# Head-minor order of Q and K, three intermediates kept in PSUM, and the sums moved ahead of the transposes

**Trace summary.** How to read it: one execution, slowest core, us unless ns; L and a number is a source line. 1 busy time by engine, 2 the same in 40 slices (tenths; PEclk the granted TensorE clock), 3 DMA queues, 4 the chain that set the end, 5 groups by cost and what they waited for, 6 DMA issues and landing times.

```text
span 1974.0 us, 19106 instructions
## 1 busy us (share of the span) xinstructions
PE 1549.1 (78%) x6368; PEld 993.3 (50%) x6368; DVE 1016.0 (51%) x1359; ACT 517.5 (26%) x731; POOL 589.2 (30%) x248
## 2 busy tenths in 40 slices
PE   7786886868878687786877868788687887877878
PEld 5543465444654346544455444555345544455534
DVE  6355653465435554355542655426455365643663
ACT  3232321422213222132222222223222232222223
POOL 4033430333304233043330433304223043231431
PEclk9888898889978899788988889888789898898878
DMA  5352223432224322333223331232312334123230
GB/s 178 112 166 84 82 77 87 121 95 76 79 84 115 96 75 81 89 108 105 65 90 99 89 113 57 92 101 85 111 59 89 99 90 138 38 91 96 65 127 22
DMA packets 92098, 183.91 MB, mean 93 GB/s; under 512 B 9447, under 2 KB 9703, under 8 KB 89692
## 3 DMA queue, kind: packets, MB, share of 16 engines
q1 hardware_dynamic: 92040, 183.27, 31.6%
HBM read 122.38 MB, written 60.87 MB: 93 GB/s over the span
## 4 chain that ended last, share of the span: by engine, by line
PE 45%; DMA 19%; DVE 13%; issue 11%; ACT 5%; POOL 4%; SPq 2%; DVEq 0%; ACTq 0%; POOLq 0%
DMA qk_rows<-qk_lo 15%; PE gb L394 8%; PE sc L562 7%; PE gb L395 6%; PE gb L396 6%; PE pv L602 6%; DVE mx L1039 5%; PE sc L549 4%; DMA qst<-qk_rows 4%; ACT probs L762 3%; PE ms L620 2%; DVE xres L1004 2%; PE pv L572 2%; POOL probs L891 2%; POOL wblk L875 1%
## 5 line engine op out<-in xcount | busy, mean ns | idle before, releaser
L891 POOL TENSOR_TENSOR probs<-probs 128x2048 f32<-128x2048 f32 x80 | 372.6, 4665 | 777.1 <-PE pv L602 776.9
L1039 DVE TENSOR_REDUCE mx<-sc 128x2 f32<-128x1024 f32 x256 | 312.0, 1219 | 160.2 <-PE sc L549 158.2
L762 ACT ACTIVATE probs<-sc 128x1024 f32<-128x1024 f32 x256 | 248.4, 1022 | 341.5 <-PE ms L620 233.5
L549 PE MATMUL sc<-kst,qst 97*128 97x512 f32 x512 | 202.4, 481 | 120.1 <-DVE mx L1039 93.4
L562 PE MATMUL sc<-qst,kst 101*128 101x512 f32 x512 | 197.2, 487 | 81.0 <-DVE qst L1071 41.3
L562 PEld LDWEIGHTS sc<-qst,kst 101*128 101x128 f32 x512 | 94.8, 219 | 222.8 <-ACT probs L762 153.3
L1045 DVE SCALAR_TENSOR_TENSOR rows<-mx,nself 128x2 fp32r<-128x2 f32 x256 | 198.3, 775 | 12.2
L549 PEld LDWEIGHTS sc<-kst,qst 97*128 97x128 f32 x512 | 98.1, 218 | 200.4 <-DVE mx L1039 134.8
L875 POOL TENSOR_TENSOR wblk<-raw,wblk 128x512 fp32r<-128x512 f32 x92 | 121.7, 1330 | 181.5 <-ACT wblk L711 180.9
L888 POOL TENSOR_TENSOR qk_lo<-q_f,q_hi 128x512 fp32r<-128x512 f32 x32 | 42.1, 1316 | 382.5 <-ACT q_hi L721 369.7
L394 PE MATMUL gb<-ts_s,wk_s 128*128 128x512 f32 x128 | 65.0, 508 | 109.1 <-DVE qk_lo L1022 109.1
(11 more groups left out here) (138 smaller groups left out, 2666.8 us busy)
## 6 DMA issues: line engine op xcount, KB each, us to landing
kst<-qk_rows SPq DMA_DIRECT2D x32, 768.0 KB
qst<-qk_rows SPq DMA_DIRECT2D x32, 768.0 KB
raw<-in_w_blk SPq DMA_DIRECT2D x64, 256.0 KB, 2.7
qk_rows<-q_hi SPq DMA_DIRECT2D x64, 256.0 KB
qk_rows<-qk_lo SPq DMA_DIRECT2D x64, 256.0 KB
qk_rows<-k_hi SPq DMA_DIRECT2D x64, 256.0 KB
ts_s<-wo_parts SPq DMA_DIRECT2D x16, 1024.0 KB, 5.8
raw<-in_Tt SPq DMA_DIRECT2D x32, 256.0 KB, 3.0
```

The costliest lines, as they stand in the source:

```text
L549: mm = pe.matmul(sc[t % 2][:, j], qst[0:K_MAX, slot, h0 + j, cols(c)], kst[0:K_MAX, slot, h0 + j, :], start=True, stop=True)
L762: act.activation(probs[:, t // 2, 2 * (t % 2):2 * (t % 2) + 2], sc[t % 2][:, :, :], ACT.Exp).then_inc(probs_ready, 1)
L891: pool.tensor_tensor(probs[:, c], probs[:, c], probs[:, other], ALU.add).then_inc(ready, 1)
L1039: dve.tensor_reduce(mx[:, c, h0:h0 + 2], sc[t % 2][:, :, :], AX.X, ALU.max).then_inc(red_ready, 1)
```

**Starting point.**

- time, median of 3: 1980.05 us (1977.55 to 1982.07)
- profiled execution: 1975.84 us, span 1974.0 us, mean granted clock 0.878
- TensorE busy: 1549.1 us (78%)
- VectorE, ScalarE, GpSimd busy: 1016.0, 517.5, 589.2 us
- chain that ended last: TensorE 45%, DMA 19% (writes of qk_lo 15%), VectorE 13%
- running maximum (L1045), 256 times: 198.3 us, mean 775 ns
- additions of probabilities on GpSimd (L891), 80 times: 372.6 us, mean 4665 ns

**Computes.**

```python
x = x + einsum('bij,bjk->bik', T[steps - 1], x)                 # L0
x = x + einsum('bnh,boh->bno', x, weight[subject]) + bias        # L1
# L2: seq1 = x, seq2 = side input
q = ((seq2 + b_self) @ Wq + bq)          # 16 heads of 32
k = (concat([seq1 + b_prev, seq2 + b_self]) @ Wk + bk)
v = (concat([seq1, seq2]) @ Wv + bv)
score_prev = q . k[:, :, :l1] * SCALE    # masked by length
score_self = (q * k[:, :, l1:]).sum(-1) * SCALE
weights = softmax(concat([score_prev, score_self]))
attn = weights[..., :-1] @ v[:l1] + weights[..., -1:] * v[l1:]
x = x + attn @ Wo + bo
x = x + einsum('bti,bio->bto', x, W[cats]) + b[cats]             # L3
```

**Modification.**

- The columns of Wq and Wk (and their biases) are put in head-minor order within a group: partition d * 4 + h instead of h * 32 + d. A write of Q or K is then one block of 128 rows of 512, and a stack row holds its four heads next to one another in DRAM. The matrix that sums the heads is changed to fit and carries the minus sign, so the own scores come out negated and are used where they lie, in PSUM (nself); the own weights (eself) lie beside them.
- The sum x2 is formed in PSUM (the sc banks); its high part is made on ScalarE, which also copies it to SBUF (x2_keep). The normalised values are kept in PSUM (ms).
- The high part of the next item's x1 is made on ScalarE, and its low part later on VectorE.
- One of the three copies of the row block (spread_rows) goes to ScalarE.
- The denominators' sums and the reciprocal of the group before come ahead of the transposes; more pieces lie before and between.

```diff
...
         mx = sb("mx", [P, C, HG])
-        nself = sb("nself", [P, C, HG])
         arg = sb("arg", [P, C, HG])
-        eself = sb("eself", [P, C, HG])
         rows = sb("rows", [P, C, ROWS])
...
         picks = nc.dram_tensor("picks", (HG, HG * D), F32, kind="Internal").ap()
-        qk_rows = nc.dram_tensor("qk_rows", (2, 2, HG, 3, DH, D), F32, kind="Internal").ap()
+        qk_rows = nc.dram_tensor("qk_rows", (2, 2, 3, P, D), F32, kind="Internal").ap()
         wo_parts = nc.dram_tensor("wo_parts", (2, P, C, D), F32, kind="Internal").ap()
...
         ms = ctx.enter_context(nc.psum_tensor("ms", [P, D], F32))
+        nself = pv[:, 0:C * HG].rearrange("p (c h) -> p c h", h=HG)
+        eself = pv[:, C * HG:2 * C * HG].rearrange("p (c h) -> p c h", h=HG)
+        x2_sums = [sc[m // 2][:, m % 2] for m in range(C)]
...
             def keep(which, s, src, places, ready, count, kept):
...
                 for t in places:
-                    sp.dma_start(qk_rows[s, which, :, t], src[:, :].bitcast(F32)).then_inc(kept, 16)
+                    sp.dma_start(qk_rows[s, which, t], src[:, :].bitcast(F32)).then_inc(kept, 16)
...
                 sp.dma_start(kst[0:ROW_MASK, s].bitcast(F32),
-                             qk_rows[s, 1].rearrange("h t d n -> (t d) h n")).then_inc(kst_in[s], 16)
+                             qk_rows[s, 1].rearrange("t (d h) n -> (t d) h n", h=HG)).then_inc(kst_in[s], 16)
                 sp.dma_start(qst[0:ROW_MASK, s].bitcast(F32),
-                             qk_rows[s, 0].rearrange("h t d n -> (t d) h n")).then_inc(qst_in[s], 16)
+                             qk_rows[s, 0].rearrange("t (d h) n -> (t d) h n", h=HG)).then_inc(qst_in[s], 16)
...
                      else:
-                        wait(pe, x3_sum, C * i)
+                        pe.wait_ge(x2_kept, C * (i + 1))
                     for j in range(2):
...
                     if t < 2:
-                        pe.wait_ge(rows_in, HG * group + h0 + 2)
+                        pe.wait_ge(rows_in, (HG - 1) * group + t + 2)
+                    if t == 1:
+                        pe.wait_ge(last_row_in, group + 1)
+                    if t < 2:
                         pe.wait_ge(red_ready, TILES * group + TILES + t - 1)
...
                     pe.wait_ge(elo_ready, group + 1)
-                    pe.wait_ge(nself_ready, group + 1)
                     for c in range(C):
...
                     pe.wait_ge(selw_ready, 1)
-                    pe.wait_ge(rows_in, HG * group + 1)
-                    wait(pe, norm_ready, group)
+                    pe.wait_ge(rows_in, (HG - 1) * group + 1)
+                    wait(pe, at_lo, group)
                     pe.matmul(ms[:, :], selw_r[0:K_SELF, :], qst[0:K_SELF, g % 2, 0, :], start=True, stop=True
...
                     max_tile(g, 5)
-                    beside_next(1)
+                    beside_next(2)
                     max_tile(g, 6)
...
                     max_tile(g, 7)
-                    beside_next(5 if g == 2 else 4)
+                    if g:
+                        beside_next(2)
+                        sums(g - 1)
+                    beside_next((4, 1, 2, 1)[g])
                     transpose_rows(g)
+                    beside_next(2 if g == 2 else 1)
                     prob_tile(g, 0)
                     prob_tile(g, 1)
-                    beside_next(2)
-                    if g:
-                        sums(g - 1)
+                    beside_next((0, 1, 1, 1)[g])
                     prob_tile(g, 2)
...
                     weigh(g, 2)
-                    beside_next(3 if g == 2 else 1)
+                    beside_next(2 if g == 2 else 1)
                     weigh(g, 3)
...
             def self_values(i, g):
...
                 act.wait_ge(gemm_ready, units(i) + U_VSELF[g] + 1)
-                wait(act, at_lo, G * i + g - 1)
+                wait(act, norm_ready, G * i + g - 1)
                 act.activation(vself[:, g % 2], gb[U_VSELF[g] % 2][:, :], ACT.Copy).then_inc(vself_ready, 1)
...
                 act.wait_ge(arg_ready, group + 1)
-                act.activation(eself[:, :, :], arg[:, :, :], ACT.Exp).then_inc(eself_ready, 1)
+                act.activation(eself, arg[:, :, :], ACT.Exp).then_inc(eself_ready, 1)
...
+            def spread_rows(i, g):
+                group, s = G * i + g, g % 2
+                act.wait_ge(rows_in, (HG - 1) * group + 1)
+                act.activation(qst[ROW_MASK:K_ALL, s, 3], qst[ROW_MASK:K_ALL, s, 0].bitcast(F32), ACT.Copy).then_inc(last_row_in, 1)
+
...
                     act.wait_ge(wo_kept, 32)
-                act.activation(at_s[:, 0, g], vself[:, g % 2], ACT.Identity, bias=bcol[:, BV, g:g + 1]).then_inc(at_hi, 1)
+                act.activation(at_s[:, 0, g], ms[:, :], ACT.Identity, bias=bcol[:, BV, g:g + 1]).then_inc(at_hi, 1)
...
+            def x1_next_block(i, m):
+                act.wait_ge(x1_sum, C * i + m + 1)
+                act.activation(x1h[:, m], raw[:, m], ACT.Copy).then_inc(x1_hi, 1)
+
...
                 def seq_block(kc):
...
+
+                def x2_block(m):
+                    act.wait_ge(x2_sum, C * i + m + 1)
+                    act.activation(x2_s[:, 0, m], x2_sums[m], ACT.Copy).then_inc(x2_hi, 1)
+
+                def x2_keep(m):
+                    act.wait_ge(x2_lo, C * i + m + 1)
+                    wait(act, out_kept[m], 16 * i)
+                    act.activation(xres[:, m], x2_sums[m], ACT.Copy).then_inc(x2_kept, 1)
...
                             w1_block(2 + n // 2)
+                            x2_block(n // 2)
                     for n in range(C):
+                        if n < 2:
+                            x2_block(2 + n)
+                        x2_keep(n)
                         seq_block(n)
...
                 else:
-                    for m in range(1, C):
-                        w1_block(m)
-                        seq_block(m - 1)
+                    w1_block(1)
+                    seq_block(0)
+                    for m in range(C):
+                        if m < 2:
+                            w1_block(2 + m)
+                            seq_block(1 + m)
+                        x2_block(m)
+                        if m:
+                            x2_keep(m - 1)
                     seq_block(C - 1)
+                    x2_keep(C - 1)
                 project_q(i, 0)
...
                         x_hi_block(i + 1, 2)
+                        x1_next_block(i + 1, 0)
                         x_hi_block(i + 1, 3)
...
                         self_values(i, g)
+                    if g:
+                        reciprocal(i, g - 1)
+                    spread_rows(i, g)
                     for t in range(TILES):
...
                         if g and t == 1:
-                            reciprocal(i, g - 1)
-                        if g and t == 4:
                             attended(i, g - 1)
+                        if g == G - 1 and not last and t in (3, 5):
+                            x1_next_block(i + 1, 1 + t // 4)
                     if g == 2:
...
                 attended(i, G - 1)
+                if not last:
+                    x1_next_block(i + 1, 3)
...
-            def split(src, hi_part, lo_part, summed, hi_ready, lo_ready, count):
-
-                dve.wait_ge(summed, count)
-                dve.tensor_copy(hi_part, src).then_inc(hi_ready, 1)
-                dve.wait_ge(hi_ready, count)
-                dve.tensor_tensor(lo_part, src, hi_part.bitcast(F32), ALU.subtract).then_inc(lo_ready, 1)
-
...
-            def split_x1(i, m):
-                split(raw[:, m], x1h[:, m], x1l[:, m], x1_sum, x1_hi, x1_lo, C * i + m + 1)
+            def x1_low(i, m):
+                dve.wait_ge(x1_hi, C * i + m + 1)
+                dve.tensor_tensor(x1l[:, m], raw[:, m], x1h[:, m].bitcast(F32), ALU.subtract).then_inc(x1_lo, 1)
             def sum_x2(i, m):
-                wait(dve, out_kept[m], 16 * i)
                 dve.wait_ge(gemm_ready, units(i) + U_L1 + m + 1)
-                dve.scalar_tensor_tensor(out=xres[:, m], in0=gb[m % 2][:, :], scalar=bcol[:, B1, m:m + 1],
+                dve.scalar_tensor_tensor(out=x2_sums[m], in0=gb[m % 2][:, :], scalar=bcol[:, B1, m:m + 1],
                                          in1=x1h[:, m].bitcast(F32), op0=ALU.add, op1=ALU.add).then_inc(x2_part, 1)
                 dve.wait_ge(x2_part, C * i + m + 1)
-                dve.tensor_tensor(xres[:, m], xres[:, m], x1l[:, m].bitcast(F32), ALU.add).then_inc(x2_sum, 1)
-                split(xres[:, m], x2_s[:, 0, m], x2_s[:, 1, m], x2_sum, x2_hi, x2_lo, C * i + m + 1)
+                dve.tensor_tensor(x2_sums[m], x2_sums[m], x1l[:, m].bitcast(F32), ALU.add).then_inc(x2_sum, 1)
+
+            def x2_low(i, m):
+                dve.wait_ge(x2_hi, C * i + m + 1)
+                dve.tensor_tensor(x2_s[:, 1, m], x2_sums[m], x2_s[:, 0, m].bitcast(F32), ALU.subtract).then_inc(x2_lo, 1)
...
-            def negative_self(i, g):
-
```

(75 more changed lines are left out.)

**Forecast.** TensorE was taken to set the pace, stopping in attention for the Q and K writes and the running maximum. 1980 - 140 - 80 - 25 = 1735 us, range 1660 to 1820.

**Effect.** The edit saved 21.8% of the run time.

The kernel after took 1547.22 us (median of 4 runs, 1544.57 to 1552.01) against 1978.8 us: a ratio of 0.782, with a 95% interval of 0.780 to 0.784. The kernel before stands at 1978.8 us here and not at 1980.05, because a fourth run was added to its three. All runs told here were in the fast state, except one of 4600 us of the kernel with scattered writes further down, which was slow and is left out.

The account below looks back on a forecast made before the run.

Parts of the forecast that it names:

- The cause given for the slow writes: Q and K row writes to DRAM: the split into four heads uses about four of sixteen engines, 102 GB/s.
- The term for the writes: TensorE's stops before groups 0, 1 and 3 shorten with faster Q and K writes: 17.5 us per item, 140 in all.
- The term for the running maximum: VectorE's running maximum, slow beside GpSimd's additions, is freed by a PSUM operand; half of 157 us on the path, 80 us.
- The term for all else: Higher clock from shorter stops, x2 sums spending less on VectorE, and the earlier reciprocal: 25 us together.
- The way to end slower: Writes stay slow; sums ahead of transposes wait for a GpSimd addition in three groups per item: 2012 us; slower, chance 0.03.
- the saving of 4.4 us put down for group 3: TensorE's stop before group 3: one half of the writes lies on the path, worth 4.4 us per item.

Follow-up runs that it names:

- the kernel with scattered writes: The kernel before with head-minor columns but its old DRAM layout, so a write's outermost dimension counts 32, not 4; 1736.3 us, ratio 0.877.

**Why the prediction was wrong in size and right in direction.**

The main cause of the outcome is the faster writing of the Q and K parts to DRAM. Put alone into the kernel before, it took the time from 1977.3 to 1727.6 us, 250 of the 432 us, and taken out of the kernel after it cost 271 us.

The step of the prediction that failed is that a stop of TensorE was priced by its length alone. The forecast put 140 us on the writes, 80 on the running maximum (VectorE's small operation that keeps the maximum) and 25 on the clock and all else. Added one after the other they brought 250, 41 and 139 us. TensorE's busy time fell by 158 us for the same 6368 matmuls, about 141 of it by the clock (an estimate: half of the busy time at half clock, 348.9 us before and 67.4 us after). The sum had at most 25 us for it.

**The cause given for the slow writes was right.** The prediction said that a write split into four heads uses about four of sixteen DMA engines, from a DMA share of 0.26 at 102 GB/s. After the change the writes ran at 0.96 and 356 GB/s. A kernel that wrote to the same places in DRAM as the kernel before, but with an outermost dimension of 32 and at 380 GB/s, took 1736.3 us, against 1727.6 us for the one with whole rows, and the intervals of the two ratios overlap. This agrees with the Trainium skill, page "DMA: Bandwidth & Descriptors", section "Why a DMA increments its semaphore by 16 and not by 1": the number of engines is the largest one up to 16 that divides the slowest dimension (of size above 1) of both sides. By that rule an outermost 4 gives 4 engines, and 32 against 128 gives 16.

**The term for the writes, 140 us, was mis-sized: it measured 250.** Idle time fell by 171 us with the writes changed alone. The forecast had taken the rate of the reads, 236 GB/s, for the new writes, which ran at 356; with that rate its own sum gives about 176 us, an estimate from the same rows. The stops before groups 0, 1 and 3 in one item, 9.23, 5.16 and 8.59 us, became 1.31, 1.18 and 1.98 us. The rest is the clock, which was priced apart and almost at nothing. TensorE's busy time fell by 80 us in that run with not one matmul less, and the mean granted clock rose from 0.878 to 0.944.

**The term for the running maximum, 80 us, held only with the other parts in place.** The mechanism was right: with one operand in PSUM the operation took 0.16 us beside GpSimd's additions and 40 us in total, and 201 us in total when the operand was put back into SBUF. The Trainium skill, page "SBUF — State Buffer", section "SBUF: two separate sides", states a reason: a port pair that VectorE with two SBUF inputs and a GpSimd instruction that reads SBUF take in turns, each for its whole length. The trace before agrees with it: an operation of 0.16 us took 4.38 us beside an addition of 4.53 us, and the two ended together, at 859.8 us. But the saving was added to the others as if it stood by itself. Alone it brought nothing (1971 us, ratio 0.994 to 1.001), since the wait for the writes grew by 91 us. On top of the fast writes it brought 41 us: the stop before group 3, down to 1.98 us with the writes alone, was back at 8.4 us, because TensorE came there earlier. Taken out of the kernel after, it cost 88 us. The forecast's 80 us are near this last case, but had no reason for it, since the rest of the change was not in that term.

**The term for all else, 25 us for clock, x2 and reciprocal together, was the worst.** From the kernel before with the fast writes and the operand in PSUM, 1686 us, to the kernel after, 1547 us, there are 139 us. By the traces 86 of them are idle time: waits for the exponentials 41.7 to 11.3 us (perhaps because the reciprocal no longer stands between two of them, which no run shows), for the copies of the row block 41.3 to 14.9, for the reductions in group 3 29.5 to 1.9 (the x1 splits have left VectorE's way), and smaller ones, less a new wait of 21.1 us for GpSimd. The other 50 us are busy time, some 37 of them the clock (busy time at half clock 141.5 against 67.4 us, half of the difference). How the 139 us divide among the parts of the change was not tried, only read from the waits; it stays open.

**The clock is what ties these together.** In the kernel before, the trace showed a clock of 0.51 within the stop of 9.23 us and of 0.50 for almost 10 us behind the next one, of 5.16 us, but the sum counted stops by their length. One stop of 4.8 us per item, added where TensorE ran on without any, cost 38 us of idle time and 18 us more of busy time, and the median of the kernel rose by 65 us; the clock was at 0.53 before the stop had ended and at 0.50 for almost 5 us behind it. The clock was also low after several short stops, none above 1.43 us (644.2 to 647.5 us in the kernel before), so not all of the 141 us lie behind long ones; how they divide is not shown.

**The way to end slower did not come.** The prediction gave as the strongest way to a slower kernel that the sums for the denominators, now earlier, wait for one GpSimd addition in three groups of every item, 2012 us. No such wait is among TensorE's waits after; what is new there is a wait of 21.1 us in all for GpSimd's split of the side input. GpSimd did hold back one thing, which the prediction missed: the writes for group 3 stand in the DMA queue behind loads that wait for GpSimd. From before to after, the stop before group 3 went from 8.59 to 8.10 us, the one before group 1 from 5.16 to 1.48 and the one before group 0 from 9.23 to 0.23. So the saving of 4.4 us put down for group 3 came with the writes alone (1.98 us), but is gone in the kernel after.

**What to carry to other kernels.**

Price a stop of TensorE by its length and by the slow matmuls behind it; in this kernel about 141 of 429 us were of the second kind, an estimate from the time at half clock. When a small saving lies ahead of a bigger wait, do not add it: first ask whether that wait ends later by as much. And where a DMA share lies near a round fraction of sixteen engines, as the 0.26 did here, look at the outermost dimension of the transfer.

**What was not expected of the hardware.**

Writes of 256 KB to DRAM moved 102 GB/s with an outermost dimension of 4, and 356 and 380 GB/s with one of 128 and 32, while it hardly mattered whether rows that follow one another in the write lay next to one another in DRAM (1727.6 and 1736.3 us). The casts and subtractions of 128x512 with all operands in SBUF took 2.32 and 1.63 us beside GpSimd instead of 0.43 and 0.69 us, so not only the operations with two inputs are held up. The clock had already fallen to 0.53 before a stop of 4.8 us was over, and it also fell behind short stops alone, of at most 1.43 us.
